# Two self-attention stages of a perceiver block: another order of the tile loops, row sums by columns of ones

## The edit

In both self-attentions the order of work on every engine is another one, and the inner loops of both are written out. The blocks of values get two more columns for each pair of heads, which hold ones, so that the matmul with the values also makes the row sums. In self-attention 1 the causal mask is written into PSUM by two matmuls with the identity, ahead of the scores that are added to it; the scores of tile t + 1 are issued within tile t, ahead of its turned output; the norm of tile t + 2 is taken within tile t. In self-attention 2 the norm, the projections and the positions of tile t + 2 and the scores of tile t + 1 are issued within tile t; four buffers hold the normed rows; the values' bias is carried through Wo once into the output row, which a matmul adds; ScalarE makes the copies of the values and of the second position table; the turned output goes to psB.

```diff
+VW = 2 * DH + 2
...
+        xn5 = [take(D) for _ in range(4)]
+        mv5 = take(2)
...
+        def weighted_values(ps):
+            return ps[:, 0:PAIRS * VW].rearrange("p (n w) -> p n w", w=VW)[:, :, 0:2 * DH]
+        def weighted_sums(ps):
+            return ps[:, 0:PAIRS * VW].rearrange("p (n w) -> p n w", w=VW)[:, :, 2 * DH:VW]
...
-            with sp.Fori(0, TILES - 1) as t:
-                positions(t + 1)
+            for t in range(1, TILES):
+                positions(t)
...
+            def clear_values(w, n):
+                pool.memset(w["vbd"], 0.0).then_inc(sem("g_zero"), 1)
+                pool.wait_ge(sem("g_zero"), 3 * n + 1)
+                for h in range(2):
+                    pool.memset(w["vbd"][h * LQ:(h + 1) * LQ, :, :, 2 * DH + h:2 * DH + h + 1], 1.0).then_inc(sem("g_zero"), 1)
+                    pool.wait_ge(sem("g_zero"), 3 * n + 2 + h)
+                pool.sem_inc(sem("g_set"), 1)
...
+            def key_blocks5(t):
+                if t:
+                    pool.wait_ge(sem("a5_content"), t)
+                key_blocks(work5, "a5", t)
...
+            def biased(t):
                 act.wait_ge(sem("a5_proj"), t + 1)
+                if t:
+                    act.wait_ge(sem("a5_content"), t)
                 q, k = psS[:, 1536:1792], psS[:, 1792:2048]
-                for dst, ps, bias, s in ((qplain, q, a5_q, "a5_qplain"), (kplain, k, a5_k, "a5_kplain"),
-                                         (work5["kT"], k, a5_k_near, "a5_k"), (qT, q, a5_q_near, "a5_q")):
+                for dst, ps, bias, s in ((work5["kT"], k, a5_k_near, "a5_k"), (qplain, q, a5_q, "a5_qplain"),
+                                         (kplain, k, a5_k, "a5_kplain"), (qT, q, a5_q_near, "a5_q")):
...
+                act.activation(efar[1], psS[:, 1536:2048].rearrange("p (h r) -> p h r", r=FAR), ACT.Copy).then_inc(sem("a5_eV"), 1)
+            def values(t):
+                act.wait_ge(sem("a5_v"), t + 1)
+                if t:
+                    act.wait_ge(sem("a5_o"), t)
+                src = psC[:, 0:512].rearrange("p (n w) -> p n w", w=2 * DH)
+                for h in range(2):
+                    r, wd = slice(h * LQ, (h + 1) * LQ), slice(h * DH, (h + 1) * DH)
+                    ins = act.activation(work5["vbd"].rearrange("p j n w -> p (j n) w")[r, :, wd], src[r, :, wd], ACT.Copy)
+                ins.then_inc(sem("a5_vbd"), 1)
...
+                if t + 2 < TILES:
+                    turned_norm(t + 2)
                 act.wait_ge(sem("a5_s"), t + 1)
                 act.activation(work5["s"], work5["s"], ACT.Exp, scale=SC_REL).then_inc(sem("a5_p"), 1)
                 attn_turned(work5, "a5", t, (psA, psB))
-                attn_turned_out("a5", t)
+                if t + 2 < TILES:
+                    biased(t + 2)
+                if t + 1 < TILES:
+                    values(t + 1)
+                if t + 2 < TILES:
+                    positions(t + 2)
+                attn_turned_out("a5", t, psB)
...
                 dve.wait_ge(sem("a2_scores"), t + 1)
                 nul = psS[:, 1536:1536 + H]
-                ch(tt(w["s"], psS[:, 512:1536].rearrange("p (h k) -> p h k", k=LQ), bc(causal[:], 1, H), ALU.add))
-                ch(dve.tensor_reduce(mx[:, 0:H], w["s"], AX.X, ALU.max))
+                score = psS[:, 512:1536].rearrange("p (h k) -> p h k", k=LQ)
+                ch(dve.tensor_reduce(mx[:, 0:H], score, AX.X, ALU.max))
                 ch(tt(mx[:, 0:H], mx[:, 0:H], nul, ALU.max))
-                ch(tt(w["s"], w["s"], bc(mx[:, 0:H], 2, LQ), ALU.subtract))
+                tt(w["s"], score, bc(mx[:, 0:H], 2, LQ), ALU.subtract)
                 tt(w["nul"], nul, mx[:, 0:H], ALU.subtract).then_inc(sem("a2_s"), 1)
                 if before is not None:
                     result(before)
                 if more:
                     queries_keys(t + 1)
                 dve.wait_ge(sem("a2_p"), t + 1)
-                ch(dve.tensor_reduce(sums[:, 0:H], w["s"], AX.X, ALU.add))
-                ch(tt(sums[:, 0:H], sums[:, 0:H], w["nul"], ALU.add))
-                ch(dve.reciprocal(rsum[:, 0:H], sums[:, 0:H]))
                 ch(tt(vnx[:].rearrange("p (h d) -> p h d", d=DH), a2_vn.rearrange("p (h d) -> p h d", d=DH),
                       bc(w["nul"], 2, DH), ALU.mult))
+                if t + 2 < TILES:
+                    norm(t + 2, t + (N2 + 2))
                 dve.wait_ge(sem("a2_o"), t + 1)
-                ch(tt(vnx[:], vnx[:], psC[:, 0:D], ALU.add))
+                ch(tt(sums[:, 0:H].rearrange("p (n h) -> p n h", h=2), weighted_sums(psC), w["nul"].rearrange("p (n h) -> p n h", h=2),
+                      ALU.add))
+                ch(dve.reciprocal(rsum[:, 0:H], sums[:, 0:H]))
+                ch(tt(vnx[:].rearrange("p (n w) -> p n w", w=2 * DH), vnx[:].rearrange("p (n w) -> p n w", w=2 * DH),
+                      weighted_values(psC), ALU.add))
                 ch.restart()
                 tt(onat[:].rearrange("p (h d) -> p h d", d=DH), vnx[:].rearrange("p (h d) -> p h d", d=DH),
                    bc(rsum[:, 0:H], 2, DH), ALU.mult).then_inc(sem("a2_on"), 1)
...
-            bvrow, borow, gain, shift = (a5_rows[:, n] for n in range(4))
+            borow, gain, shift = (a5_rows[:, n] for n in range(3))
+            dve.wait_ge(sem("a5_bvo"), 1)
+            tt(borow, borow, psB[:, 0:D], ALU.add).then_inc(sem("a5_bias"), 1)
...
+            def spread(src, dst, eps):
+                ch(dve.bn_stats(stats[:], src))
+                ch(dve.bn_aggr(dst, stats[:]))
+                ts(ve[:], dst[:, 1:2], eps, None, ALU.add).then_inc(sem("var"), 1)
+                return next(var5)
+            def normed(t, k):
+                dve.wait_ge(sem("rstd"), k + 1)
+                ts(xn5[t % 4], xt(t), mv[:, 0:1], rstd[:, 0:1], ALU.subtract, ALU.mult).then_inc(sem("xn"), 1)
+            def corners(t):
+                dve.wait_ge(sem("a5_rel"), (t + 1) * (2 * NJ * 2 * 16))
+                ch(dve.transpose(p2cT.rearrange("p h k -> p (h k)"), turn5[1].rearrange("p h k -> p (h k)")))
+                tt(corner, turn5[0], p2cT, ALU.add).then_inc(sem("a5_corner"), 1)
+            def sum5(t):
...
+                dve.wait_ge(sem("a5_y"), t + 1)
+                ch(tt(vnx[:], xn5[t % 4], psD[:, D:2 * D], ALU.add))
+                return spread(vnx[:], mv5, 1e-7)
...
+            def tile(t, w=work5):
                 dve.wait_ge(sem("a5_scores"), t + 1)
                 score = psS[:, 0:1024].rearrange("p (h k) -> p h k", k=LQ)
                 ch(dve.tensor_reduce(mx[:, 0:H], score, AX.X, ALU.max))
                 tt(w["s"], score, bc(mx[:, 0:H], 2, LQ), ALU.subtract).then_inc(sem("a5_s"), 1)
-                if before is not None:
-                    result(before, t * 2 + (N5 + (1 if left else 0)))
-                    ch(dve.tensor_copy(res5[0], res5[1]))
-                if left > 0:
-                    keys(t + 1)
-                dve.wait_ge(sem("a5_p"), t + 1)
-                ch(dve.tensor_reduce(sums[:, 0:H], w["s"], AX.X, ALU.add))
-                ch(dve.reciprocal(rsum[:, 0:H], sums[:, 0:H]))
+                if t:
+                    k = sum5(t - 1)
+                if t + 1 < TILES:
+                    corners(t + 1)
+                if t:
+                    result(t - 1, k)
                 dve.wait_ge(sem("a5_o"), t + 1)
-                tt(onat[:].rearrange("p (h d) -> p h d", d=DH), psA[:, 0:D].rearrange("p (h d) -> p h d", d=DH),
-                   bc(rsum[:, 0:H], 2, DH), ALU.mult).then_inc(sem("a5_on"), 1)
-                if left > 0:
-                    values(t + 1)
-                    ch(tt(res5[1], xn[:], borow, ALU.add))
-                if left > 1:
-                    norm(t + 2, t + (N5 + 2), t * 2 + (N5 + 2))
+                ch(dve.reciprocal(rsum[:, 0:H].rearrange("p (n h) -> p n h", h=2), weighted_sums(psA)))
+                tt(onat[:].rearrange("p (n h d) -> p n h d", h=2, d=DH),
+                   weighted_values(psA).rearrange("p n (h d) -> p n h d", h=2),
+                   bc(rsum[:, 0:H].rearrange("p (n h) -> p n h", h=2), 3, DH), ALU.mult).then_inc(sem("a5_on"), 1)
+                if t + 3 < TILES:
+                    k = spread(xt(t + 3), mv[:], 1e-5)
+                if t + 2 < TILES:
+                    keys(t + 2)
+                if t + 3 < TILES:
+                    normed(t + 3, k)
...
-                        ins = mm(ps[r, n * 2 * DH:(n + 1) * 2 * DH], w["pt"][:, n, r], w["vbd"][:, j, n, :], start=True, stop=True)
+                        ins = mm(ps[r, n * VW:(n + 1) * VW], w["pt"][:, n, r], w["vbd"][:, j, n, :], start=True, stop=True)
...
+            def mask(t):
+                for c in range(KC):
+                    mm(psS[:, 512 * (c + 1):512 * (c + 2)], ident[:], bc(causal[:], 1, HH), start=True, stop=False,
+                       skip_group_check=True)
+            def content(t):
                 pe.wait_ge(sem("a2_q"), t + 1)
                 pe.wait_ge(sem("a2_kbdG"), t + 1)
```

(177 more changed lines are left out.)

37 lines of the change are left out of this document (11 added, 26 removed).

## The program it belongs to

```python
# x (16, 64, 256) f32; _ln: layer norm without gain
x = x + L0_xattn(_ln(x), ctx_512)      # cross-attention on 1601 keys, one head
x = x + L0_attn(_ln(x))                # self-attention 1, touched
x = x + L0_ffn(_ln(x))                 # 8 experts, 2 chosen, and 2 shared
x = x + L1_xattn(_ln(x), ctx_512)      # cross-attention, 16 heads
x = x + L1_attn(_ln(x))                # self-attention 2, touched
x = x + L1_ffn(_ln(x))                 # 8 experts of 512, 2 chosen

# self-attention 1: 16 heads of 16 (8 semantic, 8 rotary), 64 keys and one null key, causal
scores = (qs @ ks_full) / sqrt(8) + (rope(qg) @ rope(kg)_full) / sqrt(8)
probs = softmax(where(mask, scores, -1e9)); out = (probs @ [v_null, v]) @ wo

# self-attention 2: 16 heads of 16, 64 keys, relative positions of both kinds
q, k, v = h @ Wq + bq, h @ Wk + bk, h @ Wv + bv;  pos_k = rel_embeddings @ Wk + bk
scores = (q @ k + gather(q @ pos_k, c2p_pos) + gather(k @ pos_k, p2c_pos).T) / sqrt(48)
out = (softmax(scores) @ v) @ Wo + bo + h
return layer_norm(out, eps=1e-7) * ln_scale + ln_bias
```

## Where the time went without the edit

| | |
|---|---|
| time, median of 3 (range) | 1581.32 us (1581.23 to 1582.61) |
| profiled execution: its time, its span | 1582.3 us, 1580.5 us |
| PE, DVE, ACT, POOL busy | 1398.2 (88%), 906.1 (57%), 712.5 (45%), 270.9 (17%) us |
| mean granted TensorE clock | 0.934 of full speed |
| transfers | 74.36 MB, mean 47 GB/s |

### One profiled run, no edit

How to read it: one execution, slowest core, us unless ns; L and a number is a source line. 1 busy time by engine, 2 the same in 40 slices (tenths; PEclk the granted TensorE clock), 3 DMA queues, 4 the chain that set the end, 5 groups by cost and what they waited for, 6 DMA issues and landing times.

```text
span 1580.5 us, 32680 instructions
## 1 busy us (share of the span) xinstructions
PE 1398.2 (88%) x13476; PEld 990.6 (63%) x13476; DVE 906.1 (57%) x1902; ACT 712.5 (45%) x1175; POOL 270.9 (17%) x256
## 2 busy tenths in 40 slices
PE   6987766999999999999999999986765639999998
PEld 3665554565666666666666666664433328889887
DVE  2446775556476777677767776764566662223222
ACT  2331221333366666666666666652222233334331
POOL 0001220000101010100000000001111045455552
PEclk9998886999999999999999999997878759999999
DMA  7782000100000000000000000005223101111100
GB/s 265 309 312 56 0 0 1 42 0 0 22 23 23 23 23 23 22 23 22 21 9 21 19 22 23 2 2 105 42 40 53 27 26 54 41 40 40 43 37 28
DMA packets 101152, 74.36 MB, mean 47 GB/s; under 512 B 75444, under 2 KB 96692, under 8 KB 98740
## 3 DMA queue, kind: packets, MB, share of 16 engines
q1 hardware_dynamic: 99780, 72.05, 15.4%
q10 hardware_dynamic: 1264, 0.72, 0.2%
HBM read 66.99 MB, written 5.77 MB: 46 GB/s over the span
## 4 chain that ended last, share of the span: by engine, by line
PE 61%; issue 31%; DVE 3%; POOL 2%; ACT 2%; POOLq 0%; DVEq 0%; ACTq 0%
PE psS L1945 11%; PE psA L1725 8%; PE psS L1712 7%; PE psC L1739 6%; PE psD L1673 5%; PE psD L1680 5%; PE psB L1725 4%; PE psB L1667 2%; PE psB L1957 2%; PE psA L1957 1%; PE psC L1957 1%; PE psD L1957 1%; PE psB L1451 1%; PE psD L1451 1%; ACT arena L794 1%
## 5 line engine op out<-in xcount | busy, mean ns | idle before, releaser
L1174 DVE TENSOR_SCALAR_CACHE_REDUCE arena<-psS 128x1604 f32<-128x1604 f32 x128 | 234.1, 1829 | 160.3 <-PE psS L1712 160.3
L787 ACT ACTIVATE arena<-arena,least 128x1604 f32<-128x1604 f32 x128 | 209.0, 1633 | 29.3 <-DVE arena L1174 29.3
L1725 PEld LDWEIGHTS psA<-ident,arena 128*128 128x128 f32 x1024 | 114.6, 141 | 98.3 <-issue 68.6
L1725 PE MATMUL psA<-ident,arena 128*128 128x128 f32 x1024 | 162.6, 281 | 6.6 <-ACT arena L794 5.8
L1394 DVE TENSOR_TENSOR region<-region,psS 128x512 f32<-128x512 f32 x64 | 44.1, 688 | 146.3 <-POOL hid_low L613 95.4
L794 ACT ACTIVATE arena<-psA 128x512 f32<-128x512 f32 x128 | 76.5, 597 | 108.4 <-PE psA L1725 108.4
L1712 PE MATMUL psS<-relbuf,region 32*128 32x400 f32 (+1 forms) x1024 | 122.1, 546 | 0.6 <-ACT relbuf L775 0.6
L1739 PE MATMUL psC<-arena 128*32 128x128 f32 (+1 forms) x3328 | 115.5, 275 | 1.0 <-DVE cT L1198 1.0
L1725 PE MATMUL psB<-ident,arena 128*128 128x128 f32 (+1 forms) x640 | 112.6, 274 | 0.0
L1945 PE MATMUL psS<-x_high,w_high 128*128 128x512 f32 x256 | 100.9, 394 | 12.9 <-DVEq L1386 12.9
L1673 PE MATMUL psD<-region,x_wk 128*32 128x401 f32 x984 | 105.5, 500 | 0.8 <-DVE arena L1168 0.7
(11 more groups left out here) (320 smaller groups left out, 2712.6 us busy)
## 6 DMA issues: line engine op xcount, KB each, us to landing
arena<-in_ctx SPq DMA_DIRECT2D x8, 1664.0 KB, 7.1
arena<-in_ctxT SPq DMA_DIRECT2D x8, 1601.0 KB, 10.3
region<-in_ctxT SPq DMA_DIRECT2D x16, 600.0 KB, 4.0
region<-in_L_ffn_w12T SPq DMA_DIRECT2D x16, 512.0 KB, 4.2
rel_scratch<-relbuf SPq DMA_DIRECT2D x18, 256.0 KB, 3.6
region<-in_L_ffn_w3T SPq DMA_DIRECT2D x8, 512.0 KB, 5.8
relbuf<-rel_scratch SPq DMA_DIRECT2D x64, 64.0 KB, 2.5
region<-in_ctxT SPq DMA_DIRECT2D x16, 200.5 KB, 2.4
```

The source lines that it names most:

```text
L787: act.activation(p4[p % 2], p4[p % 2], ACT.Exp, bias=least4[:, p % 2:p % 2 + 1], scale=-1.0, accum_out=total4[:, j, p:p + 1]).then_inc(sem ...
L1174: ts(p4[p % 2].rearrange("p (r k) -> p r k", r=QTR), psS[:, :].rearrange("p (r k) -> p r k", r=QTR)[:, :, 0:WQ], -1.0, None, ALU.mult, ALU ...
L1725: ins = pe.transpose((psA, psB)[g % 2][0:KEYS4[k], i_ * P:(i_ + 1) * P], p4[p % 2][:, k * P:k * P + KEYS4[k]], ident[:])
```

## Measured

The kernel now needs 4.8% less time.

The changed kernel takes 1506.09 us (1503.71 to 1506.61, 4 runs) beside 1581.72 us for the kernel before: ratio 0.9518, 95% interval 0.9502 to 0.9535.

A forecast was written before the change was run, and what follows sets the result against it. The order of work was taken as the bound, with neither TensorE nor VectorE full. Self-attention 2 gives 45 us less 4 for its start, self-attention 1 gives 12: 53, discounted to 49, so 1532 us, range 1515 to 1556.

The forecast's parts named there:

- the waits were the bound: Both self-attention loops: TensorE stands 4.79 us for the normalised output and again for the exponentials; next scores come behind that output.
- the floor of self-attention 2: Second self-attention: TensorE's 15.3 us a tile, with a bias matmul of some 0.4 us, become what limits the loop.
- the 1.7 and 1.1 of the forecast: Idle rest of TensorE a tile: 1.7 us of leftover waits in self-attention 2, 1.1 in self-attention 1.
- The mask matmuls of self-attention 1: Two matmuls replacing VectorE's mask add (1.22 us): about 1.65 us more for TensorE, which reaches 15 us.
- 17.0 and 16.1: Forecast us a tile in self-attention 2 and 1: 6.4 less over seven periods, 45; 1.5 less over eight tiles, 12.
- its 6.4 us less a tile: Self-attention 2: gain a tile from a mean of 23.7 us to 17.0, giving 45 us over seven periods.
- The row sums: Both self-attentions: they leave VectorE, 1.21 us a tile in each.
- VectorE was relieved: Self-attention 2: without row sums (1.21 us), value bias (0.99) and 1.4 of copies and adds, VectorE falls to about 11 us.
- the longer start: Self-attention 2: preparing two tiles first gives back about 4 us of the gain.
- The rival: Self-attention 2: VectorE's table chain adds to TensorE's 15 us; tile over 26 us, kernel about 1590; slower given 0.04.

## Looking back

### Why the prediction was right in direction and too small

**The main cause of the gain.** In the kernel before, TensorE and VectorE took turns, because the next tile's scores were issued behind this tile's output: in one period of self-attention 2 VectorE's way from the maximum to the output was 11.3 us and TensorE's from there to the next maximum 11.9, together the whole 23.2. The new order lets the two lie beside each other, and with its waits filled TensorE is granted a higher clock, which shortens its matmuls as well. Self-attention 2 gave 49.5 of the 76.6 us between the two profiled spans, self-attention 1 27.2. In self-attention 1 the place of the next scores is shown by a run: behind the output again, the stage took 165.0 us in place of 135.1, about as long as the 162.3 of the kernel before. In self-attention 2 the cause is read from the traces; no run put its scores back alone.

**Right: the waits were the bound.** The prediction said that TensorE stands waiting for the normalised output and the exponentials because the next scores come behind that output. In the loop of self-attention 2 it waited 28.0 and 12.3 us for the two, and now waits 10.0 and 0.6.

**The step that failed: TensorE's busy time was taken as fixed.** The prediction took 15.3 us a tile as the floor of self-attention 2 and 15 for self-attention 1, from matmul durations of the profile before. Those were durations at a granted clock of 0.79 and 0.84, a mixture of TensorE's two levels, 1.2 and 2.4 GHz. With the waits filled it was granted 0.95 and 1.00, and the busy time came to 12.8 and 12.9 us a tile, extra matmuls included. The scores of self-attention 1, taken as 3.31 us, took 1.94. The measured idle rest was 1.9 us a tile in both, near the 1.7 and 1.1 of the forecast. The mask matmuls of self-attention 1 were priced the same way, at 1.65 us as half of the scores' 3.31: they took 1.88 at a clock of 1.00, nearly as much as all the scores, so that this term was too small and not too large. So the periods were 14.7 and 14.8 us and not 17.0 and 16.1: 2.3 and 1.3 us over seven periods are 25 us, close to the 26.6 by which the gain was underrated. The periods taken for the kernel before were off too, but against each other. For self-attention 2 the prediction names a mean of 23.7 us, while its 6.4 us less a tile belong to 23.4; the loop had a mean of 22.5. For self-attention 1 it took 17.6 where the loop had 18.2. Taken by stage, 41 us were forecast for self-attention 2 and 49.5 measured, 12 for self-attention 1 and 27.2 measured.

That the clock follows from the filled waits is shown by a run that changed nothing else: the kernel before, with matmuls nobody reads put into the wait for the output, had a granted clock of 1.00 and 0.95 in the two loops and took 1565.74 us in place of 1582.45. It did more work in 16.7 us less. Self-attention 1 got 14.3 us of that, over half of its whole gain. In the loop of self-attention 2 the unread matmuls took 36.5 of the 121.3 us that TensorE was busy, which leaves about 12.1 us a tile where the kernel before had 14.9: the busy time falls with the clock in the old order too; but the stage got only 1.1 us of it, since there the path runs on through VectorE, and the filling also lengthens the stage's start and end. With the scores of self-attention 1 put back behind the output, TensorE waited 3.9 us in the mean for it in each tile, the clock fell back to 0.86 and the scores took 3.68 us: of the 4.1 us that a tile lost, 2.0 were slower matmuls. This is the behaviour that the Trainium skill describes in "TensorE: Matmul & The Clock Gate", section "HAM oscillation — how this bites in real kernels", where a wait in each round throttles TensorE and the next round starts slowly; the clocks of these runs, 0.84 to 1.00 and back to 0.86, agree.

**The row sums cost more than their length, and mostly through the clock.** The prediction took them off VectorE at 1.2 us a tile. With VectorE reducing them again the kernel took 1522.82 us, 16.7 more than the changed one; self-attention 1 alone lost 13.8. Where its loop had the full clock a period grew by only 0.4 us, from 15.1 to 15.5; in the other five periods the clock was about 0.90 and they took 15.8 to 17.2 us.

**VectorE was relieved more than forecast.** About 11 us a tile were expected in self-attention 2, 9.0 were measured (63.22 us over seven periods). Part of that is the starting point: the 14.6 us were those of one tile, where the loop had a mean of 13.7. The operations taken away account for about 3.5 of the 4.7 us between the means. Further, the normalising and the gain of the result, 1.12 and 1.15 us before beside GpSimd's key blocks, take 0.41 and 0.43 now that they no longer run beside them; but the norm of a coming tile, 0.41 us before, now runs there and takes 1.13, so that about 0.7 us a tile is left of this.

**Right: the price of the longer start.** Preparing two tiles first was to give back about 4 us; the time to the first softmax of self-attention 2 went from 33.5 to 37.3 us.

**The rival came true in part, and small.** A chain of table, corner, previous result and output that adds to TensorE's work would have made 1590 us. The chain is there. In the loop of self-attention 2 VectorE waits 27.7 us for the table, and behind its waits of 5.60, 6.68 and 6.99 us TensorE waits 2.20, 3.44 and 3.58 us for the output: 9.2 of the 13.5 us that TensorE is still idle in this loop. The rest of the chain lies beside TensorE's work, as long as the position matmuls are issued ahead of the output. With them just behind it the round trip closed a loop of up to 20.1 us, the stage took 177.5 us in place of 155.5 and the kernel 1529.57.

**Written-out loops** gave 4.4 us when tried alone in the kernel before; in the new order they were not tried.

**What stays open.** The pieces overlap and don't add up. In self-attention 2 the late positions cost 22.0 us and the row sums 7.1 when undone one at a time in the changed kernel. The first is no share of the gain, since in the kernel before VectorE never waited for the table. How the 49.5 us divide among the earlier scores, the row sums, the value bias folded into the output row and the copies moved to ScalarE was not tried.

### What to carry to other kernels

Where TensorE is granted less than its full clock in a loop with waits, a new order that fills the waits is worth more than the waits: price the matmuls that remain at their duration in a stretch with the full clock, which the same profile often has (here 1.94 us against 3.31 and 3.68). Unread matmuls in the waits, sized to end before the awaited operand comes, tell how much of that can be had. And when a result takes a round trip through memory, place its start ahead of the wait that it will itself prolong.

### What the runs showed of the hardware

- An operation of VectorE beside one of GpSimd can take about three times as long. In self-attention 1 of the changed kernel the product of the null key's weight and its value takes 1.26 us where it took 0.42 before; it now runs beside the key blocks:

```profile
184.88 3.00 POOL L516 TENSOR_TENSOR arena<-arena,headmask 128x512 f32<-128x512 f32 x2 [10.34 <-DVE arena L1067]
...
186.91 1.26 DVE L1088 TENSOR_TENSOR vnx<-region,arena 128x256 f32<-128x256 f32 x1
```

  The end of the slow one, 188.17, is 0.3 us behind GpSimd's end at 187.88. The Trainium skill, "SBUF — State Buffer", section "Who interferes with whom", says that a VectorE operation with two inputs in SBUF contends with GpSimd for a shared port; this row agrees.

- The loop of self-attention 2 is not even: its periods are 12.8, 16.5, 13.1, 17.0, 14.8, 17.4 and 11.4 us. In the long ones VectorE waits for the table, 6.68 us here, and TensorE then 3.44 us for the output:

```profile
1128.57 0.71 DVE L1366 STREAM_TRANSPOSE relbuf<-relbuf 128x512 f32<-128x512 f32 x1 [6.68 <-DMA relbuf<-rel_scratch]
...
1132.39 0.69 PE L1626 MATMUL psB<-ident,onat 128*128 128x128 f32 x2 [3.44 <-DVE onat L1396]
```

  In the short tile ahead of it the wait for the table was 2.73 us, and TensorE did not wait for the output. Behind the wait of 3.44 us the matmuls are slow: the turning takes 0.69 us where it took 0.44 a tile earlier, and the corners' matmuls take 1.94 where they took 1.07. The granted clock was 0.86 in this period, 1119.47 to 1136.51, and 1.00 in the one ahead of it, a mean of 0.95 over the loop:

```profile
1106.37:1119.47 13.10, 12.35 (x130) 8.23 (x129) 9.98 (x21) 7.22 (x19) 3.64 (x4) 1.00 0.48 68
1119.47:1136.51 17.04, 13.25 (x125) 8.12 (x124) 9.98 (x20) 7.32 (x19) 3.63 (x4) 0.86 0.56 81
```
